# Moving ScalarE's wait for the layer 2 B matrices behind the second half's gating in a four-layer adapter kernel

## The edit

On ScalarE the second half's exponential (`gating(1)`), the loading of the SiLU table and the gate copy and rounding (`gated(1)`) come first; then the wait for the gather (`b2_in`), the first two roundings and the first part of the split. On VectorE the first part of the split goes from ahead of the splits of x to behind them. No instruction is added or removed.

```diff
@@ ScalarE
             copy_logits(1)
             split_x(0, range(KD))
+            gating(1)
+            sc.wait_ge(const_in, 16)
+            nc.scalar.activation(unused[:], ident[:, 0:1], ACT.Silu)
+            gated(1)
             sc.wait_ge(b2_in, BATCH * 16)
             round_b2(0)
             round_b2(1)
-            gating(1)
-            sc.wait_ge(const_in, 16)
-            nc.scalar.activation(unused[:], ident[:, 0:1], ACT.Silu)
             split_b2(0, B2_AT[0])
-            gated(1)
             sc.wait_ge(a2_in, BATCH * 16)
             sc.wait_ge(hg_lo, 2)
@@ VectorE
             for o in range(KD):
                 add_x(0, o)
             gating(1)
-            split_b2(0, B2_AT[0])
             lo_x(0, 0)
             lo_x(0, 1)
             gated(1)
             lo_x(0, 2)
             lo_x(0, 3)
+            split_b2(0, B2_AT[0])
             raw = stage_a2.rearrange("p (b n) -> p b n", b=BATCH)
             ve.wait_ge(a2gu_hi, 1)
```

## What the kernel has to compute

```python
x = x + L0(x)   # x W^T + 2 * sum_e gate_e * (x A_e^T) B_e^T ; gates: softmax of the two largest of 8 logits
x = x + L1(x)   # x W^T + b + 2 * (x A[slot]) B[slot]
x = x + L2(x)   # down(silu(gate(x)) * up(x)), F = 1376, each of the three with adapter A[idx], B[idx] * 0.5
x = x + L3(x)   # (x B[id]^T) A[id]^T
```

```python
logits = einsum('btd,ed->bte', x, Wr) + one_hot(language) * 5.0
topw, topi = top_k(logits, 2); weights = softmax(topw)
gates = sum(one_hot(topi) * weights[..., None], axis=-2)
```

## The kernel as it stood

| | |
|---|---|
| time, median of 3 runs | 307.74 us (307.58 to 307.75) |
| span of the profiled execution | 304.4 us |
| mean granted TensorE clock over the span | 0.987 |
| TensorE (PE) busy | 291.7 us, 96% |
| VectorE (DVE) busy | 155.2 us, 51% |
| ScalarE (ACT) busy | 120.6 us, 40% |
| GpSimd (POOL) busy | 42.7 us, 14% |
| the chain that ended last | PE 83%, DVE 1% |

### One profiled run, no edit

How to read it: one execution, slowest core, us unless ns; L and a number is a source line. 1 busy time by engine, 2 the same in 40 slices (tenths; PEclk the granted TensorE clock), 3 DMA queues, 4 the chain that set the end, 5 groups by cost and what they waited for, 6 DMA issues and landing times.

```text
span 304.4 us, 4399 instructions
## 1 busy us (share of the span) xinstructions
PE 291.7 (96%) x1399; PEld 242.1 (80%) x1399; DVE 155.2 (51%) x251; ACT 120.6 (40%) x186; POOL 42.7 (14%) x156
## 2 busy tenths in 40 slices
PE   7999929999999999999999999999999999999993
PEld 5776727888888888888888888888888888888982
DVE  3885736798796334324325334782443234332473
ACT  4833335584874233223225326552433133322102
POOL 0235502201000111100111101310081110111000
PEclk9999986999999999999999999999999999999999
DMA  6969980005055342494154326323333484310024
GB/s 179 383 176 148 162 185 0 3 0 204 22 155 153 122 140 69 132 234 132 41 172 152 107 37 227 102 81 130 123 130 87 110 252 130 121 26 0 0 93 185
DMA packets 19602, 37.33 MB, mean 123 GB/s; under 512 B 5890, under 2 KB 11650, under 8 KB 19330
## 3 DMA queue, kind: packets, MB, share of 16 engines
q1 hardware_dynamic: 18946, 35.63, 40.2%
q0 software_dynamic: 640, 1.51, 3.2%
HBM read 26.12 MB, written 2.10 MB: 93 GB/s over the span
## 4 chain that ended last, share of the span: by engine, by line
PE 83%; DVE 1%; DVEq 0%; issue 0%
PE bank L332 23%; PE bank L333 23%; PE bank L334 23%; PE bank L344 7%; PE bank L351 4%; PE bank L593 1%; PE bank L600 1%; DVE x_sum L902 0%; PE bank L396 0%; PE bank L533 0%; PE bank L545 0%; DVEq L76 0%; DVE agu L879 0%
## 5 line engine op out<-in xcount | busy, mean ns | idle before, releaser
L332 PE MATMUL bank<-x_split,w_split 128*128 128x512 f32 x240 | 95.3, 397 | 0.3 <-DVE w_split L838 0.3
L333 PE MATMUL bank<-x_split,w_split 128*128 128x512 f32 x240 | 94.7, 395 | 0.0
L334 PE MATMUL bank<-x_split,w_split 128*128 128x512 f32 x240 | 94.4, 393 | 0.0
L332 PEld LDWEIGHTS bank<-x_split,w_split 128*128 128x128 f32 x240 | 45.8, 191 | 10.1 <-issue 0.9
L334 PEld LDWEIGHTS bank<-x_split,w_split 128*128 128x128 f32 x240 | 45.6, 190 | 9.8
L333 PEld LDWEIGHTS bank<-x_split,w_split 128*128 128x128 f32 x240 | 45.8, 191 | 8.3
L1161 POOL CAST adn<-a2dn 128x64 fp32r (+1 forms) x88 | 21.2, 284 | 196.3 <-PE bank L334 181.3
L974 DVE TENSOR_TENSOR agu<-bank,agu 128x512 f32<-128x512 f32 x22 | 15.2, 690 | 52.1 <-PE bank L351 52.1
L609 ACT ACTIVATE act_ring<-agu 128x512 fp32r<-128x512 f32 x22 | 13.9, 632 | 59.4 <-DVE agu L974 59.4
L838 DVE TENSOR_TENSOR w_split<-stage,w_split 128x1024 fp32r<-128x1024 f32 x22 | 27.0, 1225 | 17.9 <-ACT w_split L609 17.8
L332 PE MATMUL bank<-act_ring,ab_split 128*128 128x512 f32 x88 | 34.5, 392 | 0.0
(11 more groups left out here) (113 smaller groups left out, 299.6 us busy)
## 6 DMA issues: line engine op xcount, KB each, us to landing
stage<-in_w SPq DMA_DIRECT2D x22, 768.0 KB, 4.5
gu_stack<-b SPq DMA_DIRECT2D x88, 64.0 KB, 2.0
x_sum<-in_xt SPq DMA_DIRECT2D x8, 256.0 KB, 6.4
out_t<-x_sum SPq DMA_DIRECT2D x8, 256.0 KB, 2.1
b<-in_l2b SPq DMA_DIRECT2D x8, 208.0 KB, 9.1
stage<-in_l2a POOLq DMA_DIRECT2D x8, 152.0 KB, 11.4
b<-in_w SPq DMA_DIRECT2D x4, 256.0 KB, 6.1
a2dn<-in_w SPq DMA_DIRECT2D x1, 1024.0 KB, 9.2
```

Of the source, the lines that this page charges most:

```text
L332: nc.tensor.matmul(psum, w_hi, x_hi_, start=start, stop=False, skip_group_check=True)
L333: nc.tensor.matmul(psum, w_hi, x_lo_, start=False, stop=False, skip_group_check=True)
L334: return nc.tensor.matmul(psum, w_lo, x_hi_, start=False, stop=stop, skip_group_check=True)
```

## Timing with the edit

Run time went down by 2.6%.

| | before | after |
|---|---|---|
| time, median | 307.66 us (4 runs, 306.2 to 307.75) | 298.33 us (4 runs, 298.23 to 298.45) |
| span of the profiled execution | 304.4 us | 296.7 us |
| mean granted clock over the span | 0.987 | 1.000 |
| PE busy | 291.7 us | 289.1 us |

The ratio after to before is 0.9738, with an interval from 0.9684 to 0.9791: 2.1 to 3.2% faster. The two traces lie 7.7 us apart, the medians 9.3 us. In each of the four executions of after, the time is 1.7 to 1.8 us over the span (298.38 us for 296.7, 298.23 for 296.5); by the same difference the traced execution of before is one of about 306.1 us, not of 307.7 (an estimate).

What follows compares the result with a forecast made beforehand. The prediction took TensorE, busy for 96% of the span, to bound the kernel. 307.74 us less 8.5 us (5.5 us pause, 3.0 us low clock) plus 0.8 us given back made 300.0 us, range 298.9 to 302.0.

Steps and rivals of the forecast that it cites:

- The pause goes: TensorE before the second half's gate transpose: gates stand by 38.5 us, ahead of 39.17 us when wanted; 5.5 us gained.
- The low clock goes with the pause: TensorE behind the pause: 6.2 us at a granted clock of 0.51 become 3.2 us at full clock, 3.0 us less.
- Both together: The pause before the gate transpose and the low clock behind it both go: sum of gains 8.5 us.
- What is given back: From layer 1's first sum to the last split and gate operands behind it: 0.8 us of added waits.
- layer 1's first sum: The gather's work now stands nearer to the sums that feed TensorE: a stall of about 0.2 us there.
- VectorE's lag: VectorE comes later against TensorE from its masking on; 0.6 us allowed for the last split and gate operands behind it.
- the last split: VectorE's split after the masking: ends 0.7 us later against a slack of 0.77 us plus the lag.
- layer 1's masking: VectorE comes to its masking 1.6 us late against TensorE, where it waited 0.42 us before.
- what the sum was taken from: Whole kernel: gains of 8.5 us and 0.8 us given back were applied to 307.74 us, giving 300.0 us.
- A rival that fell: Run with the exponential alone moved: gain comes from B work leaving VectorE's splits and sums, so 307 us; no chance given.

## Review

### Why the prediction was right in its mechanism, and why the time still fell below its range

The forecast was 300.0 us with a range from 298.9 to 302.0; 298.33 us was measured, 0.6 us under that range, and 307.66 us before. The main cause of the gain: ScalarE no longer stands in front of the second half's gate exponential for 7.5 us, waiting for a DMA gather that the gates do not need, so TensorE loses its only long pause, 5.5 us, and the half-rate clock behind it, 2.7 to 2.9 us.

**The pause goes: right.** It was argued that the gates would stand at 38.5 us and TensorE would want them at 39.2 us. They stood at 37.92 us, and TensorE transposed them at 39.16 us without a wait. That the pause was the wait for the gather was shown from the other side: in the kernel before, with the gathers of the A matrices beside that gather put off, the gather landed 4.40 us earlier, the transpose started 4.39 us earlier, and the kernel took 301.42 us (2 runs) against 306.96 us (3 runs) beside it.

**The gate copy had to move as well: not weighed in the prediction.** With the exponential alone ahead of the wait, the copy of the transposed gates still stood behind the gather, TensorE paused 2.69 us one step later, and the kernel took 302.45 us, between before (306.26 us beside it) and after. VectorE still had the order of before there, and its move was not tried by itself.

**The low clock goes with the pause: right, its size nearly.** The prediction counted 3.0 us from a granted clock of 0.51 (the level of 1.2 GHz) over 6.2 us behind the pause. With 5.0 us of idle products put into the pause of the kernel before, TensorE's transpose started 0.14 us later than without them, the granted clock behind it was 1.00 (2.4 GHz), and the span fell by 2.7 us, from 304.4 to 301.7 us. In the pair before and after, TensorE's lead grew from 5.51 us at the transpose to 8.39 us, by 2.9 us. The Trainium skill says in "TensorE: Matmul & The Clock Gate", section "What's actually happening", that "the default state is throttled, and activity releases the throttle"; the pair of runs agrees, with 17 matmuls in 6.2 us behind the pause and 29 without it.

**Both together: right.** 8.5 us were expected, and TensorE's lead was 8.39 us at the start of layer 1.

**What is given back: right in size, its two parts off in part.** The prediction took 0.2 us at layer 1's first sum, and 0.6 us for VectorE's lag at the second half's last split and the operands behind it. The lead fell by 0.24 us at that sum, from 8.39 to 8.15 us, and to 7.76 us behind the last split, for which TensorE now waits 0.23 us; it was 7.71 us at the end. So 0.7 us came back against 0.8 us expected. Inside the second part two sizes were off. VectorE was forecast to come to layer 1's masking 1.6 us late; it came 0.9 us behind the end of TensorE's product (63.61 against 62.67 us). The last split was forecast to end 0.7 us later against TensorE; it ended 1.0 us later (10.85 us instead of 9.83 us behind the start of layer 1's second adapter product), against a slack of 0.77 us. That 0.4 us came of it instead of 0.6 us is thus in part luck.

**The step that missed: what the sum was taken from.** The net gain of 7.7 us was right for the pair of traces (304.4 to 296.7 us), but it was taken off the median of 307.74 us, while the trace was of an execution of about 306.1 us. 306.1 - 7.7 gives 298.4 us, the measured value. The kernel before is not one time but a spread: 304.84 to 307.85 us in 17 executions on one chip, against 298.23 to 298.45 us after. The kernel with the exponential alone moved, where TensorE again waits behind the gather, spread from 300.07 to 304.26 us, and its mean granted clock fell from 0.999 in the shortest run to 0.989 in the longest. In the four traces that show the gather's landing with its transfers as in before, it landed at 40.92 to 42.85 us. That the spread comes from the landing, through the pause's length and the clock behind it, fits all of this but is not shown: no long and short execution of one kernel were traced side by side. It is not the whole of the spread either, as the kernel after with idle products, which has no such pause in its trace, took 302.94 to 304.24 us.

**A rival that fell:** that the gain came from taking B work out from ahead of VectorE's sums. With VectorE's order left as it was and only the exponential moved, the kernel already went from 306.26 to 302.45 us. With the pause filled by idle products in both orders the kernels took 303.35 and 303.13 us, so without the pause the order brings no gain that these runs show. Behind the gate transpose the new order cost 0.9 us in the traces of that pair (a lead of 1.38 us became 0.45 us), much as the 0.7 us given back without the products.

### What to carry to other kernels

On an engine that works strictly in order, a wait for a transfer belongs behind all the work that does not need the transfer and that a busier engine waits for; move the whole chain (here exponential and copy), since the part left behind makes the next pause. When TensorE is the bound, count a long pause as its length plus the slow stretch behind it, where the granted clock in the trace shows one, and check the lead at several later points for what comes back. Before taking a sum from a median, check that the traced execution is near that median: the profile's span plus the usual offset (1.7 to 1.8 us here) tells it.

### What the runs showed of the hardware that was not expected

- Not each pause lowered the clock: behind 5.51 us of idle TensorE the granted clock was 0.51 over 6.2 us; behind 2.69 us, in the shortest run of the kernel with the exponential alone moved, it stayed 1.00. The three longer runs of that kernel had mean granted clocks of 0.994 to 0.989, against 0.999 in the traced one.
- Putting off 1.2 MB of gathers (8 of 152 KB) brought the 1.7 MB gather beside them (8 of 208 KB) in 4.4 us earlier, 36.95 us instead of 41.35 us, although its issues took as long, 8.48 us, and began 0.5 us later. Without that change it landed at 40.92 to 42.85 us in four traces, so about 2 us of such a distance can be chance.
